# A sandwich transformer layer: scales of up and gate moved into tanh and the down weights, one load for each weight, another order of the first loads

**Profiler page.** The page is one execution under the profiler, slowest core; times in us unless marked ns, Lnnn a source line. Parts: engine busy times, 40 slices in busy tenths (PEclk is TensorE's granted clock), DMA queues, the critical chain, the costliest instruction groups (busy, mean ns, idle before and its releaser), DMA issues.

```text
span 973.5 us, 14369 instructions
## 1 busy us (share of the span) xinstructions
PE 930.3 (96%) x4912; PEld 468.1 (48%) x4912; DVE 663.0 (68%) x1848; ACT 488.3 (50%) x1067; POOL 223.4 (23%) x352
## 2 busy tenths in 40 slices
PE   6987899999999999999999999999999999999996
PEld 3433344443564474445554474444644465433744
DVE  4396687867887677668888687658886666661441
ACT  2334355556554535564565527554564536667221
POOL 2036622022222123122132213012132113111202
PEclk9978999999999999999999999999999999999998
DMA  8966050026011003525230205006230000000000
GB/s 225 253 202 174 33 164 2 18 91 192 24 38 35 1 2 112 165 71 164 62 94 11 66 1 173 17 17 195 61 82 1 2 1 24 22 1 2 12 11 22
DMA packets 70831, 69.21 MB, mean 71 GB/s; under 512 B 7011, under 2 KB 70115, under 8 KB 70627
## 3 DMA queue, kind: packets, MB, share of 16 engines
q1 hardware_dynamic: 70758, 68.28, 24.4%
HBM read 38.51 MB, written 29.36 MB: 70 GB/s over the span
## 4 chain that ended last, share of the span: by engine, by line
PE 83%; DVE 4%; DMA 4%; ACT 3%; issue 2%; POOL 1%; SPq 1%; POOLq 0%; DVEq 0%; ACTq 0%
PE psum_X L1350 23%; PE psum_V L1305 13%; PE psum_X L1258 12%; PE psum_X L1286 12%; PE psum_X L1364 11%; PE psum_X L1331 3%; PE psum_X L1221 3%; PE psum_X L1315 1%; ACT probs L941 1%; DMA wd<-w_down_t 1%; DMA wug<-w_gate_t 1%; DVE row_max L1034 1%; POOL hT L833 1%; PE psum_X L1199 1%; DMA xa<-x 1%
## 5 line engine op out<-in xcount | busy, mean ns | idle before, releaser
L941 ACT ACTIVATE probs<-psum_X 128x512 f32<-128x512 f32 (+3 forms) x768 | 332.6, 497 | 215.7 <-PE psum_X L1286 205.5
L1350 PE MATMUL psum_X<-late,wug 128*128 128x512 f32 x512 | 254.5, 597 | 1.9 <-ACT late L972 1.7
L1258 PE MATMUL psum_X<-k_stack,q_stack 96*128 96x512 bf16 (+3 forms) x768 | 221.0, 333 | 11.5 <-DVE row_max L1034 3.0
L1040 DVE CUSTOM_DVE_ANT_0 psum_X<-psum_X,mask 128x128 f32<-128x128 f32 (+3 forms) x384 | 184.0, 504 | 65.8 <-PE psum_X L1258 64.2
L1286 PE MATMUL psum_X<-q_stack,k_stack 99*128 99x512 bf16 (+3 forms) x768 | 213.4, 329 | 5.2 <-DMA q_stack<-max_parts 1.3
L864 POOL TENSOR_SCALAR_AFFINE_SELECT probs<-probs 128x512 f32<-128x512 f32 x128 | 81.9, 642 | 442.2 <-ACT probs L941 441.9
L1037 DVE TENSOR_REDUCE row_max<-psum_X 128x1 f32<-128x512 f32 x192 | 131.5, 685 | 36.4 <-PE psum_X L1258 35.8
L1305 PE MATMUL psum_V<-probs,v_ones 128*32 128x512 f32 (+3 forms) x1536 | 145.5, 497 | 0.7 <-POOL probs L864 0.3
L1286 PEld LDWEIGHTS psum_X<-q_stack,k_stack 99*128 99x128 bf16 x768 | 71.7, 97 | 120.6 <-issue 54.3
L1258 PEld LDWEIGHTS psum_X<-k_stack,q_stack 96*128 96x128 bf16 x768 | 71.7, 99 | 120.1 <-issue 65.8
L1364 PE MATMUL psum_X<-wd,hT 128*128 128x256 f32 x512 | 126.4, 380 | 1.0 <-DVE hT L1154 0.9
(11 more groups left out here) (94 smaller groups left out, 704.0 us busy)
## 6 DMA issues: line engine op xcount, KB each, us to landing
k_stack<-k_scratch SPq DMA_DIRECT2D x24, 384.0 KB, 4.4
q_scratch<-parts SPq DMA_DIRECT2D x16, 384.0 KB, 3.2
k_scratch<-parts SPq DMA_DIRECT2D x16, 384.0 KB, 2.9
q_stack<-q_scratch SPq DMA_DIRECT2D x8, 768.0 KB, 6.1
q_stack<-q_scratch SPq DMA_DIRECT2D x16, 384.0 KB, 5.5
xr<-x SPq DMA_DIRECT2D x8, 512.0 KB, 3.9
q_scratch<-parts SPq DMA_DIRECT2D x16, 256.0 KB, 3.5
k_scratch<-parts SPq DMA_DIRECT2D x16, 256.0 KB, 4.8
```

The lines of the kernel that those rows point to most:

```text
L941: nc.scalar.activation(probs[:, slot, h, columns], src[:, columns], ACT.Exp, scale=DH ** -0.5)\
L1040: nc.vector.tensor_tensor_reduce(src[:, 0:keys], src[:, 0:keys], mask[:, CH - keys:CH], 1.0, MASKED, ALU.add, ALU.max, row_max[:, i % 2, c ...
L1258: last = nc.tensor.matmul(dst[:, keys * i:keys * (i + 1)], q_stack[0:KS, a, head + i, P * qt - CH * a:P * (qt + 1) - CH * a], k_stack[0:KS ...
L1350: last = nc.tensor.matmul(psum[bank][:], wug[:, c, j0:j0 + P], x2T[:, c, :], start=(c == 0), stop=(c == DT - 1))
```

**Timings so far.**

- median of 3 runs: 973.81 us (972.9 to 977.99)
- the profiled execution: 975.22 us, span 973.5 us
- TensorE (PE) busy: 930.3 us, 96%
- VectorE (DVE) busy: 663.0 us, 68%
- ScalarE (ACT) busy: 488.3 us, 50%
- GpSimd (POOL) busy: 223.4 us, 23%
- mean granted TensorE clock: 0.983
- DMA moved: 69.21 MB

**Computes.**

```
x = x + layernorm(attention(layernorm(x)))       # x: 4 x 1024 x 256, f32; 16 heads of 16, causal
x = x + layernorm(ffn(x))

attention: q = (x W_DQ^T) W_UQ^T;  c = x W_DKV^T;  k = c W_UK^T;  v = c W_UV^T
           softmax(q k^T / 4, causal) v, then W_O and b_O
ffn:  x = fwht(x * SU_ug) / 64
      up   = x @ W_up.T   * (Wscale_ug[:1024] * 64)
      gate = x @ W_gate.T * (Wscale_ug[1024:] * 64)
      x = fwht(silu(gate) * up * SU_dp) / 64
      x = x @ W_down.T * (Wscale_dp * 64)
```

**Patch.** The scales of up and gate are no longer multiplied into the weights. The gate's scale goes into the per-partition scale of tanh, and both scales, with the signs, into the factor by which ScalarE scales the down weights; GpSimd works that factor out in 128x8 operations. Wscale_ug is loaded as 128x16 values instead of being broadcast to 128 partitions. The loads of the weights become steps of their own: the Hadamard matrix, the signs and the scales share one semaphore, up and gate have one each, and the down weights come ahead of up. The query weights are issued from ScalarE's queue. The gate weights are issued after the k strips of the first two quads, the scales of the down weights after those of the next; the first q and k strips come in groups of 1, 1 and 2 quads in place of 2 and 2. The scheduler's due times, slacks and durations change with it.

```diff
-QUAD_GROUPS = [[(0, 2), (2, QUADS)], [(quad, quad + 1) for quad in range(QUADS)]]
+QUAD_GROUPS = [[(0, 1), (1, 2), (2, QUADS)], [(quad, quad + 1) for quad in range(QUADS)]]
...
-    "project": [(-0.546, -0.418), (-0.290, -0.237)],
-    "values": [(-0.064, -0.044), (0.010, 0.060)],
+    "project": [(-0.486, -0.358), (-0.304, -0.251)],
+    "values": [(-0.064, 0.232), (0.001, 0.051)],
...
-SLACK = {"PE": 58.0, "ACT": 128.0, "DVE": 80.0, "Pool": 256.0, "SP": 360.0}
+SLACK = {"PE": 58.0, "ACT": 128.0, "DVE": 64.0, "Pool": 205.0, "SP": 1152.0}
...
-CAPS = {"sa": 2, "st": 4, "gu": 4}
+CAPS = {"sa": 2, "st": 4, "gu": 5}
...
+FIRST_LOADS = (-0.80, -0.30)
 AT_ENDS = {
-    ("context", 0, 0): (0.046, 0.459), ("ffn", 0, 0): (0.283, 1.170), ("project", 0, 0): (-0.640, -0.263),
-    ("scores", 0, 0): (0.013, 0.240), ("values", 0, 0): (0.047, 0.067), ("context", 0, 1): (0.450, 1.040),
...
+    ("context", 0, 0): (0.063, 0.532), ("ffn", 0, 0): (0.283, 1.170), ("project", 0, 0): (-0.077, -0.057),
+    ("scores", 0, 0): (0.177, 0.243), ("values", 0, 0): (0.577, 0.597), ("context", 0, 1): (0.450, 1.040),
...
-        return {"ident load": [], "proj load": [], "mask load": [], "w load": [], "d load": [("k first", 0, 1, 1)], "s load": [("d load",)],
...
+    if kind in ("ident load", "uq load", "kv load", "h load", "mask load", "w load", "d load"):
+        return []
+    if kind in ("g load", "s load", "wq", "ln1 sums", "signs", "minus", "wq copy", "wug", "wd", "wd scale", "wd fold"):
+        return {"g load": [("k first", 0, 0, 0)], "s load": [("k first", 0, 0, 1)], "wq": [("uq load",)],
...
+                "minus": [("h load",), ("ckv copy", 0, 0)], "wq copy": [("wq",)],
+                "wug": [("g load" if rest and rest[0] > 1 else "w load",), ("minus",), ("q", 0, 0, 1)],
...
-        first = [("x load", 0, 0), ("ident load",), ("proj load",), ("x load", 0, 1), ("mask load",), ("w load",), ("d load",), ("s load",),
+        first = [("x load", 0, 0), ("uq load",), ("ident load",), ("kv load",), ("h load",), ("x load", 0, 1), ("mask load",),
+                 ("d load",), ("w load",), ("g load",), ("s load",), ("signs",), ("minus",), ("mix", 0, 0), ("mix", 0, 1),
...
+                if kind == "h load":
+                    sp.dma_start(hada, hadamard).then_inc(h_loaded, 16)
+                    sp.dma_start(signs_ug[:], su_ug).then_inc(h_loaded, 16)
+                    sp.dma_start(signs_dp[:], su_dp).then_inc(h_loaded, 16)
+                    sp.dma_start(scales_ug[:], wscale_ug.rearrange("(t p) -> p t", p=P), allow_slow_non_contiguous=True)\
+                      .then_inc(h_loaded, 16)
                 if kind == "w load":
-                    sp.dma_start(hada, hadamard).then_inc(w_loaded, 16)
-                    sp.dma_start(signs_ug[:], su_ug).then_inc(w_loaded, 16)
-                    sp.dma_start(signs_dp[:], su_dp).then_inc(w_loaded, 16)
-                    sp.dma_start(wug[:, :, 0:J], w_up_t.rearrange("(t p) j -> p t j", p=P)).then_inc(w_loaded, 16)
-                    sp.dma_start(wug[:, :, J:2 * J], w_gate_t.rearrange("(t p) j -> p t j", p=P)).then_inc(w_loaded, 16)
+                    sp.dma_start(wug[:, :, 0:J], w_up_t.rearrange("(t p) j -> p t j", p=P)).then_inc(w_loaded[0], 16)
+                if kind == "g load":
+                    sp.dma_start(wug[:, :, J:2 * J], w_gate_t.rearrange("(t p) j -> p t j", p=P)).then_inc(w_loaded[1], 16)
...
-                    sp.dma_start(scale_ug, wscale_ug.partition_broadcast(P)).then_inc(scales_loaded, 16)
...
+                    pool.wait_ge(signs_ready, 1)
+                    nc.gpsimd.tensor_tensor(signs_dp[:], signs_dp[:], scales_ug[:, 0:JT], ALU.mult).then_inc(signs_ready, 1)
+                    pool.wait_ge(signs_ready, 2)
+                    nc.gpsimd.tensor_tensor(signs_dp[:], signs_dp[:], scales_ug[:, JT:2 * JT], ALU.mult).then_inc(signs_ready, 1)
+                    pool.wait_ge(signs_ready, 3)
+                    nc.gpsimd.tensor_scalar(scales_ug[:], scales_ug[:], 0.5, None, ALU.mult).then_inc(signs_ready, 1)
...
-                if kind == "wug fold":
-                    i, c = rest_
-                    if n == 0:
-                        pool.wait_ge(scales_loaded, 16 * 4)
-                    wait_taken(pool, "wug", i, c)
-                    w = wug[:, c, CH * i:CH * (i + 1)]
-                    nc.gpsimd.tensor_tensor(w, w, scale_ug[:, CH * i:CH * (i + 1)], ALU.mult).then_inc(ug_folded, 1)
...
+                if kind == "uq load":
+                    act.dma_start(w_dq_sb, w_dq.rearrange("(t p) c -> p t c", p=P)).then_inc(proj_loaded, 16)
+                    act.dma_start(w_uq_sb, w_uq_t.rearrange("(t p) c -> p t c", p=P)).then_inc(proj_loaded, 16)
...
                 if kind == "minus":
-                    act.wait_ge(w_loaded, 16 * 5)
+                    act.wait_ge(h_loaded, 16 * 4)
...
-                    nc.scalar.activation(tanh_g[:, jt % 2], psum[place(*step)[0]][:], ACT.Tanh, scale=0.5)\
+                    nc.scalar.activation(tanh_g[:, jt % 2], psum[place(*step)[0]][:], ACT.Tanh, scale=scales_ug[:, JT + jt:JT + jt + 1])\
...
-                        pe.wait_ge(ug_folded, FOLDS[0])
+                        for n in range(FOLDS[0]):
+                            wait_taken(pe, "wug", *divmod(n, DT))
```

More of the change, by code:

```diff
@@ L50 @@
 WINDOWS = {
-    "project": [(-0.546, -0.418), (-0.290, -0.237)],
-    "values": [(-0.064, -0.044), (0.010, 0.060)],
+    "project": [(-0.486, -0.358), (-0.304, -0.251)],
+    "values": [(-0.064, 0.232), (0.001, 0.051)],
     "maxima": [(-0.407, 0.783), (-0.407, 0.783)],
-    "scores": [(0.012, 0.283), (0.400, 1.000)],
-    "context": [(0.020, 0.413), (0.616, 1.189)],
+    "scores": [(0.013, 0.283), (0.400, 1.000)],
+    "context": [(0.018, 0.421), (0.631, 1.204)],
     "ffn": [(0.466, 0.960), (1.069, 1.450)],
 }
-SLACK = {"PE": 58.0, "ACT": 128.0, "DVE": 80.0, "Pool": 256.0, "SP": 360.0}
+SLACK = {"PE": 58.0, "ACT": 128.0, "DVE": 64.0, "Pool": 205.0, "SP": 1152.0}
 TAIL = {"PE": 205.0, "ACT": 140.0, "DVE": 125.0, "Pool": 95.0, "SP": 100.0}
@@ L61 @@
 TILES = {"pv": "128x32", "k": "64x128", "v": "64x128"}
-CAPS = {"sa": 2, "st": 4, "gu": 4}
+CAPS = {"sa": 2, "st": 4, "gu": 5}
 BUFFERED = ("sa", "st", "gu")
 FOLD_FROM, FOLD_STEP = -0.40, 0.02
+FIRST_LOADS = (-0.80, -0.30)
 AT_ENDS = {
-    ("context", 0, 0): (0.046, 0.459), ("ffn", 0, 0): (0.283, 1.170), ("project", 0, 0): (-0.640, -0.263),
-    ("scores", 0, 0): (0.013, 0.240), ("values", 0, 0): (0.047, 0.067), ("context", 0, 1): (0.450, 1.040),
[L68 to L73, removed]
+    ("context", 0, 0): (0.063, 0.532), ("ffn", 0, 0): (0.283, 1.170), ("project", 0, 0): (-0.077, -0.057),
+    ("scores", 0, 0): (0.177, 0.243), ("values", 0, 0): (0.577, 0.597), ("context", 0, 1): (0.450, 1.040),
+    ("ffn", 0, 1): (0.988, 1.488), ("project", 0, 1): (-0.179, -0.159), ("scores", 0, 1): (0.395, 0.999),
+    ("values", 0, 1): (0.096, 0.158), ("project", 1, 0): (-0.860, -0.573), ("project", 1, 1): (-0.288, -0.202),
+    ("context", 3, 0): (0.003, 0.245), ("ffn", 3, 0): (0.388, 1.461), ("project", 3, 0): (-0.640, -0.510),
+    ("scores", 3, 0): (0.097, 0.304), ("values", 3, 0): (0.265, 0.419), ("context", 3, 1): (0.385, 0.921),
+    ("ffn", 3, 1): (0.975, 1.408), ("project", 3, 1): (-0.409, -0.308), ("scores", 3, 1): (0.348, 0.948),
+    ("values", 3, 1): (0.061, 0.410),
 }
@@ L85 @@
     "low": "Pool", "mask": "Pool", "ln1 root": "Pool", "lna root": "Pool", "lnx root": "Pool", "lnf root": "Pool",
-    "add": "Pool", "wug fold": "Pool", "wd fold": "Pool", "mix": "Pool", "signs": "Pool",
-    "x load": "SP", "ident load": "SP", "proj load": "SP", "mask load": "SP", "w load": "SP", "d load": "SP", "s load": "SP", "xr load": "SP", "store": "SP", "q load": "SP",
+    "add": "Pool", "wd fold": "Pool", "mix": "Pool", "signs": "Pool",
[2 rows of a table added]
     "k load": "SP", "k first": "SP", "max load": "SP", "out": "SP",
@@ L119, in quads_in, with group_of @@
     return range(*QUAD_GROUPS[a][part])
+def group_of(a, quad):
+    return next(i for i in range(len(QUAD_GROUPS[a])) if quad in quads_in(a, i))
 def streams():
@@ L178, in took @@
         "wo add": 1380, "lna sums": 270, "lna add": 1580, "lnx sums": 1680, "gate": 610, "up": 610, "dn sums": 900,
-        "mix": 2300, "signs": 450, "minus": 250, "low": 1110, "mask": 637, "ln1 root": 1427, "lna root": 1900,
-        "lnx root": 1900, "lnf root": 1560, "add": 1200, "wug fold": 1220, "wd fold": 1360,
-        "x load": 504, "ident load": 504, "proj load": 4032, "mask load": 1008, "w load": 2520, "d load": 504, "s load": 2016,
+        "mix": 2300, "signs": 1300, "minus": 250, "low": 1110, "mask": 637, "ln1 root": 1427, "lna root": 1900,
+        "lnx root": 1900, "lnf root": 1560, "add": 1200, "wd fold": 1360,
+        "x load": 504, "ident load": 504, "uq load": 1008, "kv load": 3024, "h load": 2016, "mask load": 1008, "w load": 504, "g load": 504,
+        "d load": 504, "s load": 1512,
```

(94 more changed lines are left out.)

**Effect.** The edit saved 2.3% of the run time.

| | before | after |
|---|---|---|
| median | 975.65 us (972.9 to 977.99, 4 runs) | 953.65 us (951.24 to 955.06, 4 runs) |
| span of the profiled execution | 973.5 us | 949.4 us |
| TensorE busy | 930.3 us | 920.1 us |
| mean granted TensorE clock | 0.983 | 0.997 |
| DMA moved | 69.21 MB | 68.17 MB |

The ratio is 0.9773, with a 95% interval of 0.9746 to 0.9799: 22 us less. The spans of the two profiled executions lie 24.1 us apart, as the one after is the fastest of its four. The matmuls are the same 4912.

What follows compares the result with a forecast made beforehand. TensorE was taken as close to filled from 150 us on, leaving a 20.6 us pool in the ragged start. Two waits (6.0 us) plus 6 of the other 14.6 us gave 12 us: 973.8 - 12 = 962 us, range 951 to 974.

Steps and rivals of the forecast that it cites:

- the ragged start: Before 150 us, with rows for 24 to 100 us: 12.0 us of TensorE idle time plus 8.6 us of clock loss, 20.6 us.
- two waits of TensorE: TensorE's 3.8 us wait for the mixing and 2.2 us before the first scores, 6.0 us, all counted as gain.
- the other 14.6 us of idle time and lost clock: Rest of the 20.6 us pool in the ragged start; about half, 6 us, counted as gain.
- first scores would start near 28 us: At the start: k parts about 3 us earlier, strips landing in 4 to 5 us, first scores near 28 instead of 35.6 us.
- row maxima some 7 us earlier: VectorE's row maxima, which pace the ragged start, begin some 7 us earlier, following the earlier first scores.
- Early parts: Small loads on their own semaphore let ScalarE's k parts start about 3 us earlier, no longer behind the gate weights.
- GpSimd loses sixteen multiplications and the queue 1 MB: GpSimd loses sixteen folds of up and gate, and 1 MB of broadcast scales is not moved; no separate time given.
- The way to the other side: New order starves first score products or feed-forward, opens idle time, keeps clock low: about 982 us; slower given 0.14.

**Why the prediction was right in direction and place, and half in size.**

The main cause: between 24 and 150 us TensorE no longer idles behind late weights and row maxima, and it keeps its full clock. Idle time there fell by 11.3 us, and 10.0 us that a granted clock of 0.80 to 0.97 had cost came back. Together that is 21.4 of the 24.1 us between the two profiled executions, whose medians lie 22.0 us apart. What opens this, as far as the runs tell, is the early load of the down weights. It lets GpSimd do its two mixing stages on them at 25 to 35 us, where VectorE has no work, instead of at 83 to 92 us, and so TensorE has their transforms at hand while VectorE paces it. With that load made late again (issued at 72.5 us) the changed kernel took 973.4 us, no less than the kernel before (ratio 0.9998); the scheduler made another order for it, so that run does not part the load from the order.

It does so only with an order made for it. With the old due times the changed kernel took 965.1 us; the new due times on the old loads made the kernel slower, 980.4 us; and one changed assumption of the scheduler about a transfer, with no operation touched, took the changed kernel to 983.4 us.

Point by point:

- That the time can come only from the ragged start was right in the main. The idle time and lost clock of 24 to 100 us were put at 20.6 us; 18.4 us of these came back. Another 3.0 us came from 100 to 150 us, which the forecast put at nothing.
- The gain was put at 12 us: two waits of TensorE, 6.0 us together, and 6 of the other 14.6 us of idle time and lost clock. This second term was mis-sized: 12.4 us came back in its place, all 8.6 us of the clock among them, as the granted clock is 1.00 in every stretch from 24 to 150 us. No row was given for taking less than half of it; that the time lies within 951 to 974 us all the same is owed to the width of that range.
- That TensorE's waits for the mixing (3.8 us) and for the first k strips (2.2 us) go was right; neither is in the waits after.
- That first scores would start near 28 us and row maxima some 7 us earlier failed. The k parts did start 3 us earlier (17.4 instead of 20.5 us), but the first k strip was issued only 1.7 us earlier, at 25.45 us, and took 5.9 us to land, not 4 to 5: it was there at 31.3 us. Weights were not what had held the strips up in the kernel before, as none was under way then: the last had landed at 20.3 us and the next was issued at 71.8 us. The strip of 768 KB that took 8.40 us shared the queue with parts and other strips. Then the new order puts projections of the next half ahead of the scores, so that they started at 34.20 instead of 35.64 us and the row maxima 1.9 us earlier.
- Early parts were hardly needed either. With the parts held back by a weight load again, to 22.75 us, and first scores at 40.19 us, all orders kept, the time was 956.4 us, 0.9781 of the kernel before instead of 0.9773. By these two ratios that is 1 us, by the medians 3 us. TensorE has other work for most of the time until then.
- That GpSimd loses sixteen multiplications and the queue 1 MB was counted among the reasons. The multiplications are eight, and all of it counts for some 2 us at most: with the scales put back, in the same order, the kernel took 955.7 us.
- The way to the other side was an order that opens idle time and keeps the clock low, at about 982 us. The changed kernel did not go that way, but two others did, at 980.4 us (the new due times on the old loads) and 983.4 us (the changed assumption).

How the 20 us of the late down weights divide stays open in part. In that run GpSimd's mixing fell on VectorE's normalization (7.90 us for four instructions), TensorE waited 6.9 us for one transposition of row maxima, and the idle time and clock of 24 to 100 us cost 12.3 us more than in the changed kernel. With load and mixing early and only TensorE's transforms of the down weights made late, from 104.3 us on where the run with the late load has them too (104.0 us), the kernel took 957.7 us; so the place of these matmuls explains about 4 us. The other 8.9 us between the spans, behind 100 us, cannot be told from the new order that the scheduler made for the late load: another order alone has cost 30 us. Two orders that were made with the down weights early and lost behind 100 us left 2.5 us idle and a full clock up to there, but a third, made with the old due times, lost 4.9 us more than the changed kernel from 24 to 100 us. That the 12.3 us come from the mixing and not from the order is therefore argued, not shown. Holding the gate weights back behind the first k strips was not tried by itself.

**What to carry to other kernels.**

Read idle time of TensorE together with the granted clock behind it, and when a change closes the gaps, count what that clock cost in full: here all 8.6 us of it from 24 to 100 us came back. Read both from the rows, as one does not follow from the other: in one order TensorE idled for 7.6 us between 100 and 150 us at a granted clock of 1.00. Where work with no dependence on the pacing engine waits only for a weight, load that weight before the paced stretch, and put GpSimd's long two-input operations where VectorE has nothing to do. In a kernel whose order is made by a scheduler, a part put back also changes the order: keep the order fixed, or run an order changed alone beside it, before the difference is put down to the part.

**What the runs showed of the hardware beyond what was expected.**

TensorE's clock fell in a run of short gaps. In the kernel before it was at 1.00 up to 52 us and at 0.50 from 53 us on, and these two gaps are the longest between the matmuls from 45 to 60 us, the second already behind the fall (start, us, engine, line, operation, tiles, idle time before it):

```profile
52.85 0.50 PE L1258 MATMUL psum_X<-k_stack,q_stack 96*128 96x384 bf16 x1 [0.92 <-DVE max_rest L1057]
...
54.56 0.50 PE L1258 MATMUL psum_X<-k_stack,q_stack 96*128 96x384 bf16 x1 [1.11 <-DVE row_max L1034]
```

GpSimd's mixing, additions and subtractions of 128x1024 with two inputs in SBUF, held VectorE's normalization up: with the down weights loaded late again, four instructions of 128x256 f32 took 7.90 us, up to 2.50 us each, where the same four take 1.37 us in the kernel before while GpSimd is idle. Row maxima, which read PSUM, were not held up: seven of 128x512 during the mixing of the kernel before took 682 ns each, beside 679 ns for all 32 from 24 to 110 us:

```profile
L1034 DVE TENSOR_REDUCE row_max<-psum_X 128x1 f32<-128x512 f32 x7 | 4.4, 682 | 0.8 <-PE psum_X L1258 0.8
```

The Trainium skill, "SBUF — State Buffer", section "Who interferes with whom", says that VectorE and GpSimd share a pair of ports, which the first to issue holds for its whole instruction, that `tensor_scalar` in its two-port mode takes part in that, and that `tensor_reduce` does not on this chip. Both cases here agree, 7.90 us and 682 ns.

A tanh whose scale is a column of SBUF is slower than one with a constant: 688 ns after, 598 ns before, for 128x512 (line, engine, operation, tiles, count, busy, mean ns, idle before; first the kernel after, then before).

```profile
L992 ACT ACTIVATE late<-psum_X,scales_ug 128x512 f32<-128x512 f32 x64 | 44.0, 688 | 69.4 <-PE psum_X L1361 69.2
```

```profile
L980 ACT ACTIVATE late<-psum_X 128x512 f32<-128x512 f32 x64 | 38.3, 598 | 70.1 <-PE psum_X L1350 70.0
```

The Trainium skill, "ScalarE: Activation LUTs", section "What ACT_TABLE_LOAD costs", puts a pointer operand at about 93 ns; the trace has 90. These 5.7 us in all lie off the path here: in the chain of waits that ended last the tanh holds 0.5 us, and ScalarE is busy 52% of the span.
